# Where TensorE sums the first batch's score masks: between the linear layers of the two batches

## The diff under test

The sums become a function of the batch, and the linear layers are cut into the two chunks of each batch: TensorE now does the linear layers of batch 0 (8 tiles), the sums of batch 0, the linear layers of batch 1, the sums of batch 1. The waits of each instruction, the PSUM places and the other engines' streams stay as they are. The sums' line is L2549 in the changed kernel.

```diff
-                    for c in range(NC_):
-                        through_block(c)
-                    for t in range(NT):
-                        q = t % TB
-                        if q == 0:
-                            continue
-                        pe.wait_ge(s_gt, t)
-                        for a in range(q):
-                            mm = pe.matmul(larger(t), GT[a][:, (q - a) * P:(q - a + 1) * P], one_b[:, :],
-                                           start=a == 0, stop=a == q - 1)
-                        mm.then_inc(s_cs, 1)
+                    def masks_counted(b):
+                        for q in range(1, TB):
+                            t = b * TB + q
+                            pe.wait_ge(s_gt, t)
+                            for a in range(q):
+                                mm = pe.matmul(larger(t), GT[a][:, (q - a) * P:(q - a + 1) * P], one_b[:, :],
+                                               start=a == 0, stop=a == q - 1)
+                            mm.then_inc(s_cs, 1)
+
+                    for b in range(B):
+                        for c in range(NC_ // B):
+                            through_block(NC_ // B * b + c)
+                        masks_counted(b)
```

## What the kernel has to compute

```python
def _L0_ffn_ref(x, w_router, w_block):
    CAPACITY_RATIO = 0.75
    B, L, D = x.shape
    k = max(1, int(L * CAPACITY_RATIO))
    scores = jnp.einsum('bld,d->bl', x, w_router)
    _, top_idx = jax.lax.top_k(scores, k)
    selected = jnp.take_along_axis(x, top_idx[:, :, None], axis=1)
    processed = jax.nn.gelu(jnp.einsum('bkd,de->bke', selected, w_block))
    batch_idx = jnp.arange(B)[:, None]
    out = x.at[batch_idx, top_idx].set(processed)
    return out
...
    x = x + _L0_ffn_ref(_L0_cond2_ref(x, ...), ...)
```

## Where the time went without the edit

| | us |
|---|---|
| median of three runs | 429.85 |
| the three runs | 429.85, 431.01, 426.05 |
| span of the profiled execution | 429.5 |
| TensorE busy with matmuls in it | 313.6 |
| VectorE busy | 205.8 |
| ScalarE busy | 135.5 |
| GpSimd busy | 150.0 |

### Its profile

The page is one execution under the profiler, slowest core; times in us unless marked ns, Lnnn a source line. Parts: engine busy times, 40 slices in busy tenths (PEclk is TensorE's granted clock), DMA queues, the critical chain, the costliest instruction groups (busy, mean ns, idle before and its releaser), DMA issues.

```text
span 429.5 us, 5737 instructions
## 1 busy us (share of the span) xinstructions
PE 313.6 (73%) x1625; PEld 212.9 (50%) x1625; DVE 205.8 (48%) x748; ACT 135.5 (32%) x428; POOL 150.0 (35%) x243
## 2 busy tenths in 40 slices
PE   1899999799998787851866950688999991579610
PEld 0366666478564453420634520457888880247500
DVE  5255444246233746650375300455555650775496
ACT  1357775620114652510200000004555551144200
POOL 1359988600200011374007776002655653000000
PEclk9999999999978558675896995699999996599955
DMA  6959700000890000001002222203555523710005
GB/s 166 277 159 325 209 2 1 1 2 2 237 242 2 0 0 2 0 2 33 2 0 98 100 98 98 74 0 98 157 160 157 147 79 109 239 53 0 2 14 182
DMA packets 36186, 37.85 MB, mean 88 GB/s; under 512 B 5422, under 2 KB 31791, under 8 KB 36146
## 3 DMA queue, kind: packets, MB, share of 16 engines
q1 hardware_dynamic: 31762, 28.90, 23.5%
q0 software_dynamic: 3408, 8.41, 5.6%
q10 hardware_dynamic: 976, 0.08, 0.2%
HBM read 21.74 MB, written 16.55 MB: 89 GB/s over the span
## 4 chain that ended last, share of the span: by engine, by line
PE 27%; DVE 10%; issue 7%; another core or an unknown queue 5%; DMA 2%; ACT 1%; POOL 1%; POOLq 0%; DVEq 0%; SPq 0%
PE psU L2468 7%; PE psY L2486 3%; PE psU L2534 3%; PE psY L2519 2%; PE psG L2458 2%; PE psY L2403 2%; PE psG L2392 2%; PE psU L2392 2%; DVE WGU L2755 2%; DVE GT L2734 1%; DVE WGU L2759 1%; DMA YR<-YS 1%; DVE HH L2687 1%; DVE SA L2683 1%
## 5 line engine op out<-in xcount | busy, mean ns | idle before, releaser
L2372 POOL DMA_INDIRECT YS<-YB,IB x39 | 38.4, 984 | 54.8 <-DVE IB L2697 31.2
L2468 PE MATMUL psU<-WGU,XT 128*128 x156 | 40.3, 381 | 0.3 <-ACT XT L2572 0.3
L2403 PE MATMUL psY<-SD,HH 128*128 128x256 f32 x64 | 18.8, 446 | 28.7 <-DVE HH L2687 28.7
L2572 ACT COPY XT<-psG 128x256 f32<-128x256 f32 x39 | 14.6, 378 | 77.4 <-PE psG L2458 77.4
L2403 PEld LDWEIGHTS psY<-SD,HH 128*128 128x128 f32 x64 | 14.0, 225 | 34.8 <-DVE HH L2687 23.5
L1194 POOL TENSOR_SCALAR UU<-UU,rs 128x257 f32<-128x257 f32 x32 | 29.8, 931 | 0.0
L1359 ACT ACTIVATE UU<-UU,nm 128x129 f32<-128x129 f32 x64 | 28.4, 452 | 0.7 <-DVE nm L1468 0.7
L2468 PEld LDWEIGHTS psU<-WGU,XT 128*128 128x128 f32 x156 | 26.7, 190 | 2.8 <-issue 0.6
L1468 DVE CUSTOM_DVE_ANT_0 UU<-psS,BI 128x129 f32<-128x129 f32 x64 | 19.1, 356 | 17.0 <-PE psS L1247 17.0
L2356 POOL DMA_INDIRECT XS<-AI,SI x16 | 15.6, 973 | 29.1 <-DVE SI L2661 24.6
L1193 POOL TENSOR_SCALAR UU<-UU,rs 128x129 f32<-128x129 f32 x32 | 19.6, 612 | 16.3 <-DVE rs L1478 16.1
(11 more groups left out here) (312 smaller groups left out, 721.0 us busy)
## 6 DMA issues: line engine op xcount, KB each, us to landing
XS<-PZ SPq DMA_DIRECT2D x1, 5011.5 KB, 20.4
XB<-XS SPq DMA_DIRECT2D x39, 128.5 KB
YR<-YS SPq DMA_DIRECT2D x4, 1024.0 KB, 5.3
BI<-in_bias SPq DMA_DIRECT2D x4, 512.0 KB, 9.0
out_dram<-WGU SPq DMA_DIRECT2D x4, 512.0 KB, 3.0
X<-in_x SPq DMA_DIRECT2D x2, 768.0 KB, 10.3
BI<-in_bias SPq DMA_DIRECT2D x4, 256.0 KB, 8.2
Wo<-in_wo SPq DMA_DIRECT2D x1, 1024.0 KB, 7.1
```

The lines of the kernel that those rows point to most:

```text
L2372: pool.indirect_dma_start(YS[:, :], bass.IndirectOffsetOnAxis(ap=IB[:, b, n:n + 1], axis=0), YB[i][:, n, :], None, bounds_check=2 * NTOK - ...
L2403: mm = pe.matmul(psY[c % 2][:, t, :], HH[n % 2][:, t * P:(t + 1) * P], SD[:, m, :], start=m == 0 and t % 2 == 0, stop=m == NS_ - 1, skip_g ...
L2468: mm = pe.matmul(psU[b % 2][:, n * D:(n + 1) * D], XT[b % 2][:, k, n * P:(n + 1) * P], WGU[:, k, bass.ds(which[b], 1), :].rearrange("p a m ...
```

## A guess before measuring

The end was taken to hang on TensorE's order, with VectorE waiting for mask sums behind 16 linear tiles. Terms: -6.91 + 0 + 0 + 0 = -6.9 us, from the median 429.85 to 422.9 us, range 419.0 to 425.0.

## On the chip

Run time went down by 1.5%.

Over 20 runs of each, the changed kernel has its median at 420.52 us (415.26 to 428.12) and the kernel before at 427.45 us (421.88 to 431.44); the ratio is 0.985 with a 95% interval of 0.981 to 0.988. It is taken from the runs of each kernel that lie within 1.5% of its fastest, so it isn't quite the quotient of the two medians (0.984). So the change makes the kernel 1.2 to 1.9% faster, some 5 to 8 us. The forecast was 422.9 with a range of 419.0 to 425.0, and 6.9 us less than before.

What follows compares the result with a forecast made beforehand.

Steps and rivals of the forecast that it cites:

- What bounds the end: Last stage: VectorE stood still 11.2 us before the second batch's comparisons, released by TensorE's mask sums queued behind 16 linear tiles.
- (a) The gain: First batch's mask sums no longer stand behind linear tiles 8 to 15; VectorE restarts at 396.60, 6.91 us earlier.
- (b) The new wait on TensorE: First batch's sums wait for GT tiles; that wait is over 4.1 us before TensorE reaches it, cost nothing.
- each us pushes by one: If GT came late, each us of TensorE's wait would push the second batch's linear layers by one us.
- (c) The second batch's delay: Second batch's linear layers start 0.69 us later; its GELUs and sums have 8 us to spare, price nothing.
- without waits for GT in either: Sign of being right: TensorE's two groups of 28 sums, near 395.6 and 403.4, show no wait for GT tiles.
- a GT wait in the middle: Sign of being wrong: TensorE waiting for GT tiles in the middle of its linear stretch.
- (d) Sharing: Second batch's comparisons, 8.14 us on VectorE, now run beside linear layers and GELUs; price between -0.06 and +0.1, taken as 0.
- 15.7 us to matter: Rival, second batch on TensorE becomes the end: needs 15.7 us to matter, 22.6 to lose; slower has chance 0.02.
- The prediction's case for that: Against a lower TensorE clock: granted clock 0.95 and 1.00 from 375 to 385 us despite waits of 0.7 us between groups.
- nothing would happen: Rival: VectorE's 11.2 us wait is for something else that comes at 403.5; time stays at 429.85, chance 0.03.
- sharing: Rival: comparisons run slower beside linear layers; 10% slower gives 423.8 us, 40% gives 426.2; chance 0.03.

## Review

### Why the prediction was right, point by point

**What bounds the end.** The reading of the chain, the wait and the timeline held. Taking the overwriting away (second set) removed the wait, and moving the sums moved it by 0.87 us a tile, over four positions.

**(a) The gain.** -6.91 us forecast, 6.90 in the tails, 6.9 between the medians, 5 to 8 by the interval of the ratio. VectorE goes on at 390.80, in the time of before (5.80 us later) 396.60, as forecast. Taking the steady pace of the GELUs rather than half of the chain's 14.01 was right: the first eight tiles took 7.10 us in the chain, of which the start is a part, and what is left for the other eight is 14.01 - 7.10 = 6.91.

**(b) The new wait on TensorE.** None, as forecast. The experiment with the sums ahead of all tiles shows what was hidden: with the cover gone, TensorE's linear layers were pushed by 3.1 us, and the clock dipped on top for another 1.6, which the prediction's sentence (each us pushes by one) did not have.

**(c) The second batch's delay.** L2749 (L2747 before) comes at 406.37, in the time of before 406.37 + 5.80 = 412.17, forecast 412.2. Told in that time too, the second sums come at 397.52 + 5.80 = 403.3, forecast about 403.4, and the last GELU ends at 398.10 + 5.80 = 403.9, forecast 403.8. The sums end at 404.3 instead of 404.1: the prediction said "without waits for GT in either" and overlooked that the seventh GT tile of the second batch would come behind them, at 398.11 + 5.80 = 403.9. Its sign of being wrong, a GT wait in the middle, was meant for the first batch's sums, and there is none. Room forecast 8 us, by the multiplied tiles 7.8.

**(d) Sharing.** Nothing, as forecast from the first batch's comparisons: from its first comparison to its last the second batch takes 390.80 to 398.95, 8.15 us for 8.14.

**The rivals.** Twice the second batch's work didn't make it the end and three times did, as worked out (15.7 us to matter, where it takes 7.6). The clock stayed at 1.00. The prediction's case for that rested on stretches where TensorE was busy 4.2 of 5 us at a clock of 0.95 and 1.00; with the sums ahead of all tiles, waits of 0.15 to 0.69 us between them were followed by the lower clock, so those stretches alone would not have settled it. That nothing would happen is excluded by the wait of 4.3 us, and sharing by the line above.

**The numbers.** 422.9 was forecast and 420.5 measured, and the 2.4 us between them are not in the mechanism. They are in the base: the three runs of before had their median at 429.85, twenty have it at 427.45. And the sentence that the median lay 0.35 above the profiled span suggested too small a distance between span and run: the results list both for each run of the changed kernel, and a run's time lies 1.7 us above its own span (418.52 and 416.8). The profiled execution of before was thus a run of some 431.2 us, one of the longer ones. The forecast took over this base, and the range held because it allowed for the scatter of the three runs.

### What to carry to other kernels

Where an engine in the last stage waits for small work that stands behind large work on another engine, the gain of moving it is the large work's duration back to the point at which the inputs are ready, and no more (from 4 tiles ahead of the sums to none, the tail fell only from 30.4 to 30.2 us); put it there, and check that what it now delays has more room than its own length. Ask also why the waiting engine must wait at all: here it wanted a buffer, and a second set of GT tiles (36 x 128 numbers of 2 bytes, 9 KB in each partition) gained more than the reordering, both together nearly all of the wait. And compare two single profiles from a point that both share, not by their spans.

### What the runs showed of the hardware that was not expected

The 5.80 us between the two profiled executions ahead of the tail arise in the second attention, where the code is the same: its first matmul (L704) starts at 122.5 us before and at 123.1 in the changed kernel, and the first of a later stage (L2403) at 229.0 and 222.9. That is 106.5 us against 99.8, of which the small differences ahead of it and behind it take back 0.9. Two stretches of it, before and then the changed kernel:

```profile
145.00:155.00 10.00, 10.00 (x46) 5.93 (x44) 5.22 (x17) 3.22 (x11) 0.48 (x2) 0.50 0.00 0
155.00:165.00 10.00, 8.10 (x34) 4.19 (x32) 3.77 (x12) 6.44 (x22) 1.00 (x2) 0.56 0.00 0
```

```profile
145.00:155.00 10.00, 8.10 (x54) 4.81 (x53) 6.83 (x25) 5.95 (x23) 1.49 (x3) 0.84 0.00 0
155.00:165.00 10.00, 8.29 (x47) 4.01 (x45) 6.53 (x20) 2.80 (x11) 0.73 (x1) 0.84 0.01 2
```

The granted clock is 0.50 to 0.56 in one and 0.84 in the other, with 80 matmuls done in these 20 us against 101; the tails start at 388.69 and 382.89. Other profiles show both patterns, without regard to the kernel: the version with two sets (tail from 383.28) has the second, the one with the sums ahead of all tiles (from 388.79) the first. Over the 20 runs of the changed kernel the mean granted clock goes from 0.881 at a span of 413.5 us to 0.849 at 426.4. So this stage runs with more or less of the lower clock level in different executions, and the time goes with it, by 6.7 us between these two. That the clock is the cause is read from this agreement and not tried, and what tips it is open.

The clock's dip in the experiment with sums ahead of all tiles came late: TensorE had been dense again for about 1 us when the clock fell, and it stayed low for some 3.4 us of full work. The price of the sparse stretch appeared in the dense one behind it.
